# Two decoder layers on eight cores: a Silu gate and VectorE products in the first experts, the shared expert first, quartered scores, and the latent core in the attention

## The chip, the cores and the metric

One Trainium2 chip, eight cores. Each core runs the same program on its own eighth of the batch: 16 of the 128 sequences, 64 tokens each, 128 features, so 1024 tokens per core. No core waits for another. The metric is the device time of the slowest core, in microseconds. The engines are TensorE (PE; its weight loads are PEld), VectorE (DVE), ScalarE (ACT), GpSimd (POOL) and SyncE (SP, which issues the transfers).

## The reference

Two pre-norm layers, each with attention, a second mixing step and experts. The change touches the first layer and the preparation of the second.

```python
# layer 0, attention (16 heads of 8 features, 64 keys)
scores = einsum('bhqd,bhkd->bhqk', Q, K) / sqrt(8) + 0.3 * log(mask + 1e-6)
x = x + (softmax(scores) @ V) @ Wo + bo
x = x + q * scan(0.9 * r + ctx * ctx)          # q = layernorm(x)
# layer 0, experts: 8 routed (top 2 of a softmax) and one shared
def swiglu(h):
    g, l = minimum(h[..., ::2], 7.0), clip(h[..., 1::2], -7.0, 7.0)
    return g * sigmoid(1.702 * g) * (l + 1.0)
y = einsum(swiglu(h1 * h3), w2) + b2            # h1, h3 = xt @ w1, xt @ w3, plus biases
x = x + einsum('te,etd->td', cw, y) + shared
# layer 1, attention with latent matrices of rank 64
head_mats = 0.5 * (core + core.T) / 16 + head_residual - head_residual.mean(0)
att = softmax(causal((latent @ head_mats) @ latent.T / 8))
```

## The kernel before

Everything is float32. Tokens stand in 8 tiles of 128 (TILE), and in two halves of 512. `first_layer` writes one program per engine. After a straight head (norm of the rows, projections, spreading of the keys) each engine runs `at_ticks`: for each tick, its stages in the order of the list, each with (first tick, count, function). An engine executes strictly in that order and waits at semaphores, so a stage that is late holds up all that stands behind it.

**Head and attention (ticks 0 to about 11).** `spread_keys` writes `kblock`, in `key_memory`: for each of 16 heads a copy of the keys times a column of `head_mask` that is zero outside the head's 8 rows. Per half of the tokens 16 copies of 128x512 are needed, shared between DVE (L735), ACT (L965) and POOL (L394) by BY_DVE, BY_ACT and BY_POOL; `scores` (L523) of a half waits for all of them. `scores(i)` is 4 matmuls of 512 columns over all 128 rows, in two column tiles (`tile_position=(0, b * S)`). Then tile i goes `add_bias` and row maximum on DVE (L743, L745), `shift` on POOL (L400), `exponentials` (L980), `turn_weights` (PE L535), `evacuate_weights` (L985), `weigh_values` (L546), `normalise` (L749, L751), output projection (L573), `residual` and `cross` (L770 to L780) with two norms that POOL inverts, and `front`, which turns the normed rows and splits them in a high part and a low part for the matmuls of the experts.

**Experts (ticks 11, BODY, to 31).** There are 18 bodies: 9 experts (EX) for each half. Expert m on tick 11 + m:

- PE `hidden_products`: 4 products of three passes each (L43, L44, L45), into 4 banks. Banks of a pair are written again only once ACT and DVE have read them (`first_ready`, `product_ready`).
- ACT `body`: first factor plus bias (L1031 twice). DVE `products`: second factor times first (L831 twice), then the two clamps (L835 gate, L836 linear).
- ACT `tangents` (L1040) and `shift_linear` (L1023: half of l + 1); DVE `gate` (L843); POOL `multiply` (L432). g * sigmoid(1.702 g) is made as half of g times (1 + tanh).
- Three ticks later PE `outputs` (L636), ACT `weigh` (L1054, four times, by the routing weight `cw`), and POOL `add` into the rows (L440) a tick after that. The bias of the down projection is an output of its own.

The routing runs beside: `gate_logits` (PE L592), `route_scores`, `route_exponentials`, `route_pick` and `route_mix` (DVE L792 to L822), at ticks 11, 12, 13 and 14 for the first half and 16 to 19 for the second. Expert order is 0 to 7, then the shared one with weight 1.

**Preparation of layer two.** `combine` (11 steps on POOL from tick 14) makes the head matrices; `latent_products`, `latent_high`, `latent_low` turn them to `w_high` and `w_low` (PE, DVE, DVE); `measure_next`, `normalise_next`, `evacuate_next`, `part_next` (all DVE) norm the first half for layer two; `ask` makes its first products at ticks 29 and 30, and `queries_next` copies them out. Layer two (`second_layer`) starts after a barrier; the change leaves its instructions as they are.

## Time and profile before

| | before |
|---|---|
| device time, runs | 420.21, 422.03, 430.92 us; median 422.03 |
| profiled execution | 420.7 us; span of its slowest core 418.9 us (cores 415.2 to 418.9) |
| first layer | 0 to 190 us (head to 22, attention to 83, experts to 188, barrier) |
| second layer | 190 to 418.9 us |
| busy share of the span | PE 86%, DVE 75%, ACT 53%, POOL 49% |
| DVE in the experts' stage, 83 to 178 us | busy 85.25 of 95 us |

The page of the profile gives for each engine its busy time, then rows by line. "Idle before" is the time an engine stood before the instructions of a group, with what ended it. A matmul record is one pass; a float32 matmul leaves two records. PE's records overlap, so its cadence is the distance between starts and not the length of a record. The granted clock is a share of 2.4 GHz: 1.00 is 2.4 GHz, 0.50 is 1.2 GHz. The chain of what ended last goes back only to the barrier at 190 us, so the first layer is read from the timeline.

### The profile page before, as it was taken

The page shows a single profiled execution, that of the slowest core. Times are in us where ns is not written, and L with a number is a line of the kernel's source. Part 1 is how long each engine was busy: PE and PEld are TensorE (multiplying, and loading weights), DVE is VectorE, ACT ScalarE, POOL GpSimd, SP SyncE. Part 2 cuts the span into 40 slices and gives each one's busy share as a digit, 9 for nine tenths or more (in the row PEclk, how much of TensorE's full clock was granted, in tenths as well). Part 3 has the DMA queues.
Part 4 walks back from the last instruction along what each step waited for, and adds up shares of the span by engine and source line. Part 5 has one row for each costly group of instructions (what it writes and reads, how often), then busy time and mean ns, then how long its engine had stood idle before and what let it go on. Part 6 is the DMA issues. An engine that isn't in the chain of part 4 may idle for free.

```text
span 418.9 us, 8105 instructions; the slowest of 8 cores (415.2 to 418.9 us)
## 1 busy us (share of the span) xinstructions
PE 359.2 (86%) x2888; PEld 289.0 (69%) x2888; DVE 314.7 (75%) x639; ACT 221.9 (53%) x430; POOL 204.8 (49%) x268
## 2 busy tenths in 40 slices
PE   1787697696797997977988988998999999999995
PEld 0333456565586776766877767887987888888884
DVE  4769779659899999965898656978987447765454
ACT  3826656458585677663446973633565555222220
POOL 4648649734397567662866851753873131000000
PEclk9989998689898999998999999999999999999999
DMA  7400000320000000006200000300020110000000
GB/s 170 155 2 1 2 3 0 133 67 0 2 1 2 1 0 2 1 2 223 82 2 2 3 0 2 104 0 2 2 100 2 50 52 1 2 0 2 27 0 25
DMA packets 4601, 12.82 MB, mean 31 GB/s; under 512 B 1289, under 2 KB 1426, under 8 KB 4434
## 3 DMA queue, kind: packets, MB, share of 16 engines
q1 hardware_dynamic: 4562, 12.32, 9.3%
q8 instruction: 23, 0.38, 0.4%
q14 instruction: 16, 0.13, 0.1%
HBM read 11.79 MB, written 0.52 MB: 29 GB/s over the span
## 4 chain that ended last, share of the span: by engine, by line
PE 33%; DVE 13%; issue 4%; POOL 3%; ACT 2%; DVEq 0%; POOLq 0%; ACTq 0%
PE two_bank L1632 6%; PE two_bank L43 5%; PE two_bank L45 5%; PE two_bank L44 5%; PE two_bank L1582 3%; PE two_bank L1532 2%; DVE two_scored L1685 1%; PE two_bank L1546 1%; PE two_bank L1557 1%; DVE two_ptx_low L1775 1%; DVE two_scored L1758 1%; POOL two_scored L1312 1%; DVE two_top L1687 1%; PE two_bank L1420 1%; DVE two_feed_memory L177 1%
## 5 line engine op out<-in xcount | busy, mean ns | idle before, releaser
L43 PE MATMUL one_bank<-kept_xnT_high,one_up_high 128*128 128x512 f32 x72 | 32.0, 444 | 12.9 <-DVE one_key_memory L831 11.8
L2009 ACT ACTIVATE kept_qT<-two_bank 128x512 f32<-128x512 f32 x32 | 19.0, 597 | 45.3 <-PE two_bank L45 45.3
L1835 DVE TENSOR_TENSOR kept_qT<-two_bank,kept_qT 128x512 f32<-128x512 f32 x32 | 21.8, 690 | 22.0 <-PE two_bank L45 19.8
L432 POOL TENSOR_TENSOR one_key_memory<-one_key_memory 128x512 f32<-128x512 f32 x17 | 22.5, 1325 | 24.0 <-DVE one_key_memory L843 21.7
L1031 ACT ACTIVATE one_key_memory<-one_bank,one_up_b 128x512 f32<-128x512 f32 x36 | 24.6, 691 | 17.8 <-PE one_bank L45 12.0
L1632 PEld LDWEIGHTS two_bank<-two_key_memory,kept_qT 128*128 128x128 f32 x256 | 30.6, 192 | 1.4 <-issue 0.3
L1632 PE MATMUL two_bank<-two_key_memory,kept_qT 128*128 128x128 f32 x256 | 31.2, 276 | 0.2 <-DVE kept_x L1848 0.2
L831 DVE SCALAR_TENSOR_TENSOR one_key_memory<-one_bank,one_up_b,one_key_memory 128x512 f32<-128x512 f32 x36 | 25.5, 742 | 7.4 <-PE one_bank L45 5.5
L44 PE MATMUL one_bank<-kept_xnT_low,one_up_high 128*128 128x512 f32 x72 | 30.6, 425 | 0.0
L45 PE MATMUL one_bank<-kept_xnT_high,one_up_low 128*128 128x512 f32 x72 | 30.5, 423 | 0.0
L43 PEld LDWEIGHTS one_bank<-kept_xnT_high,one_up_high 128*128 128x128 f32 x72 | 14.8, 205 | 18.1 <-issue 13.0
L43 PE MATMUL two_bank<-kept_xnT_high,two_up_high 128*128 128x512 f32 x64 | 26.5, 414 | 0.0
L1054 ACT ACTIVATE one_key_memory<-one_bank,one_cw 128x128 f32<-128x128 f32 x72 | 20.3, 365 | 10.6 <-DVE one_cw L822 6.1
L45 PE MATMUL two_bank<-kept_xnT_high,two_up_low 128*128 128x512 f32 x64 | 25.2, 393 | 0.0
L400 POOL TENSOR_TENSOR early_scored<-early_scored,one_top 128x1024 f32<-128x1024 f32 x8 | 16.9, 2113 | 16.8 <-DVE one_top L745 16.8
L44 PE MATMUL two_bank<-kept_xnT_low,two_up_high 128*128 128x512 f32 x64 | 25.0, 391 | 0.0
L440 POOL TENSOR_TENSOR kept_x<-one_key_memory,kept_x 128x512 f32<-128x512 f32 x18 | 24.1, 1340 | 0.3
L523 PE MATMUL one_bank<-one_key_memory,early_q_all 128*64 128x512 f32 x64 | 17.8, 681 | 7.4 <-DVE early_scored L743 4.0
L1337 POOL TENSOR_TENSOR two_scored<-two_scored,two_top 128x1024 f32<-128x1024 f32 x8 | 15.2, 1904 | 10.9 <-DVE two_top L1761 10.9
L1344 POOL TENSOR_TENSOR two_e<-two_e,two_inv 128x1024 f32<-128x1024 f32 x8 | 15.2, 1904 | 10.9 <-DVE two_inv L1768 10.9
L1312 POOL TENSOR_TENSOR two_scored<-two_scored,two_top 128x1024 f32<-128x1024 f32 x8 | 15.5, 1939 | 9.5 <-DVE two_top L1687 9.5
L636 PEld LDWEIGHTS one_bank<-one_down_memory,one_key_memory 128*128 128x128 f32 x144 | 18.2, 191 | 2.5 <-issue 1.5
(342 smaller groups left out, 1060.3 us busy)
## 6 DMA issues: line engine op xcount, KB each, us to landing
one_up<-in_up SPq DMA_DIRECT2D x3, 768.0 KB, 8.7
two_ao_memory<-in_up SPq DMA_DIRECT2D x4, 512.0 KB, 4.6
two_key_memory<-in_down SPq DMA_DIRECT2D x1, 1024.0 KB, 4.7
one_down_memory<-in_down SPq DMA_DIRECT2D x1, 576.0 KB, 5.7
kept_x<-in_x SPq DMA_DIRECT2D x2, 256.0 KB, 5.9
one_r_memory<-in_ctxT SPq DMA_DIRECT2D x1, 512.0 KB, 8.0
two_causal<-in_causal SPq DMA_DIRECT2D x1, 512.0 KB, 5.2
two_feed_memory<-in_ctx SPq DMA_DIRECT2D x1, 512.0 KB, 6.4
```

Of the source, the lines that this page charges most:

```text
L43: pe.matmul(out, w_high, m_high, start=True, stop=False)
L44: pe.matmul(out, w_high, m_low, start=False, stop=False)
L45: return pe.matmul(out, w_low, m_high, start=False, stop=True)
L432: pool.tensor_tensor(hidden[:, m % R, :], gated[:, m % R, :], prod[:, m % R, 1, :], ALU.mult).then_inc(hidden_ready, 1)
L440: pool.tensor_tensor(rows, weighed[:, n % RING], rows, ALU.add).then_inc(added, 1)
L831: dve.scalar_tensor_tensor(out=prod[:, m % R, hf, :], in0=bank[:, H_BANK + 2 * hf + 1, :], scalar=up_b[:, ei, 2 * hf + 1:2 * hf + 2], in1= ...
L1031: act.activation(first[:, m % R, hf, :], bank[:, H_BANK + 2 * hf, :], ACT.Identity, bias=up_b[:, ei, 2 * hf:2 * hf + 1]).then_inc(first_re ...
L1054: last = act.activation(weighed[:, n % RING, j, :], product[:, j, :], ACT.Copy, scale=cw[:, s * JT + j, y:y + 1])
L1312: pool.tensor_tensor(by_head(scored[:, i % 2, :]), by_head(scored[:, i % 2, :]), wide(top[:, i % 2, :]), ALU.subtract).then_inc(shifted_re ...
L1632: last = pe.matmul(bank[:, EXPERT_BANK + m % 2, at], hidden[:, m % RING, c, at], down[:, m % E, c, :], start=(c == 0), stop=(c == 1))
L1835: dve.tensor_tensor(hidden[:, m % RING, hf, :], bank[:, H_BANK + 2 * hf + 1, :], first[:, m % RING, hf, :], ALU.mult)\
L2009: act.activation(first[:, m % RING, hf, :], bank[:, H_BANK + 2 * hf, :], ACT.Silu).then_inc(first_ready, 1)
```

## The change

1. **Scores in quarters.** `head_mask` has 8 columns, each good for head n in the rows of the lower 64 partitions and head n + 8 in the upper ones. `kblock` halves: 8 copies per half of the tokens, not 16. The 4 matmuls of `scores` each read 64 rows and write 64, at the four corners of the array.
2. **Gate.** ACT computes Silu(1.702 g) in one activation; the factor 1/1.702 goes into the routing weights, and the bias row is multiplied back. DVE's `multiply` makes (l + 1) times the gate in one operation. `tangents`, `shift_linear`, DVE's `gate` and POOL's `multiply` are gone.
3. **Shared expert first**, and the first half's routing earlier: logits, scores and exponentials ahead of the first expert in tick 11, `route_pick` in tick 11, `route_mix` in tick 12.
4. **Latent core.** `latent_w` is loaded before the context; `combine` has 8 steps, at ticks 2 to 4; the core is added by PE (a second matmul in each `latent_products`).
5. **Norm of layer two on ScalarE**: `normalise_next`, `evacuate_next` and `latent_high` go from DVE to ACT.

```diff
-        BY_DVE, BY_ACT, BY_POOL = (range(0, 4), range(4, 7), range(0, 3), range(3, 6)), \
-            (range(7, 8), range(8, 9), range(6, 8), range(8, 10)), (range(9, 13), range(13, H), range(10, 13), range(13, H))
-        COMBINE, LATENT, NEXT, ASK = BODY + 3, BODY + 9, BODY + EX + ADD_LATER, BODY + 2 * EX
+        BY_DVE, BY_ACT, BY_POOL = (range(0, 2), range(2, 3), range(0, 2), range(2, 3)), \
+            (range(3, 4), range(4, 5), range(3, 4), range(4, 5)), (range(5, 6), range(6, HP), range(5, 6), range(6, HP))
+        COMBINE, LATENT, NEXT, ASK = 2, BODY + 9, BODY + EX + ADD_LATER, BODY + 2 * EX
...
+            sp.dma_start(kept.latent_w[:, :], io["latent_w"][:, :]).then_inc(latent_in, 16)
...
-                pool.tensor_tensor(hidden[:, m % R, :], gated[:, m % R, :], prod[:, m % R, 1, :], ALU.mult).then_inc(hidden_ready, 1)
...
-                        last = pe.matmul(s_ps[b * S:(b + 1) * S, hf * ST:(hf + 1) * ST], q_all[:, at],
-                                         kblock[:, hf * HP:(hf + 1) * HP, at], start=True, stop=True, tile_position=(0, b * S))
+                        rows = slice(hf * S, (hf + 1) * S)
+                        last = pe.matmul(s_ps[b * S:(b + 1) * S, hf * ST:(hf + 1) * ST], q_all[rows, at],
+                                         kblock[rows, :, at], start=True, stop=True, tile_position=(hf * S, b * S))
...
+                pe.matmul(bank[:, NEXT_BANK, :], basis, core[:, None, :].broadcast_to([LR, HP, LR]), start=False, stop=True).then_inc(latent_done, 1)
...
-                dve.scalar_tensor_tensor(out=gated[:, m % R, :], in0=tanh[:, m % R, :], scalar=1.0, in1=prod[:, m % R, 0, :],
-                                         op0=ALU.add, op1=ALU.mult).then_inc(gated_ready, 1)
+                dve.scalar_tensor_tensor(out=hidden[:, m % R, :], in0=prod[:, m % R, 1, :], scalar=1.0, in1=gated[:, m % R, :],
+                                         op0=ALU.add, op1=ALU.mult).then_inc(hidden_ready, 1)
...
-                act.activation(tanh[:, m % R, :], prod[:, m % R, 0, :], ACT.Tanh, scale=ALPHA / 2).then_inc(tanh_ready, 1)
+                act.activation(gated[:, m % R, :], prod[:, m % R, 0, :], ACT.Silu, scale=ALPHA).then_inc(gated_ready, 1)
```

On VectorE, here is what stands from the last `normalise` of the attention to the second expert. Before, the logits of the first half are read (L792, L793) after expert 0's products and tile 7's residual, and the rest of the routing comes two ticks later:

```order
L751 TENSOR_TENSOR early_angle_memory<-one_bank,one_inv 128x128
L831 SCALAR_TENSOR_TENSOR one_key_memory<-one_bank,one_up_b,one_key_memory 128x512 x2
L835 TENSOR_SCALAR one_key_memory<-one_key_memory 128x512
L836 TENSOR_SCALAR one_key_memory<-one_key_memory 128x512
```

```order
L792 TENSOR_REDUCE one_mx<-one_bank 128x4
L793 TENSOR_TENSOR one_shifted<-one_bank,one_mx 128x32
L831 SCALAR_TENSOR_TENSOR one_key_memory<-one_bank,one_up_b,one_key_memory 128x512 x2
```

In the changed kernel the same place reads (L780 is now the maximum of the logits, L820 the product, L824 and L826 the clamps, L787 to L793 the picking):

```order
L739 TENSOR_TENSOR early_angle_memory<-one_bank,one_inv 128x128
L780 TENSOR_REDUCE one_mx<-one_bank 128x4
L781 TENSOR_TENSOR one_shifted<-one_bank,one_mx 128x32
L820 SCALAR_TENSOR_TENSOR one_key_memory<-one_bank,one_up_b,one_key_memory 128x512 x2
L824 TENSOR_SCALAR one_key_memory<-one_key_memory 128x512
L826 TENSOR_SCALAR one_key_memory<-one_key_memory 128x512
```

The logits' two reads moved ahead of expert 0's products, and the picking follows in the same tick. On ScalarE, experts 6 and 7 with the exponentials of the second half's routing between them read before (L1031 first factor, L1040 tangent, L1023 linear part, L1013 exponential, L1054 weighing):

```order
L1031 ACTIVATE one_key_memory<-one_bank,one_up_b 128x512 x2
L1040 ACTIVATE one_key_memory<-one_key_memory 128x512
L1023 ACTIVATE one_key_memory<-one_key_memory 128x512
L1013 ACTIVATE one_ex<-one_shifted 128x32
L1054 ACTIVATE one_key_memory<-one_bank,one_cw 128x128 x4
L1031 ACTIVATE one_key_memory<-one_bank,one_up_b 128x512 x2
L1040 ACTIVATE one_key_memory<-one_key_memory 128x512
L1023 ACTIVATE one_key_memory<-one_key_memory 128x512
```

and now (L995 first factor, L1003 Silu, L981 exponential, L1017 weighing):

```order
L995 ACTIVATE one_key_memory<-one_bank,one_up_b 128x512 x2
L1003 ACTIVATE one_key_memory<-one_key_memory 128x512
L981 ACT_TABLE_LOAD
L981 ACTIVATE one_ex<-one_shifted 128x32
L1017 ACTIVATE one_key_memory<-one_bank,one_cw 128x128 x4
L995 ACTIVATE one_key_memory<-one_bank,one_up_b 128x512 x2
L1003 ACT_TABLE_LOAD
L1003 ACTIVATE one_key_memory<-one_key_memory 128x512
```

One activation of two is gone from each expert, and two table loads have come in. A third stands before the first Silu, and a fourth at the start of layer two.

## Rows read from the trace of the kernel before

**Rows 1.** Windows by stage: us, busy by engine, then granted clock, DMA share, GB/s.
```profile
22.00:83.00 61.00, 48.16 (x455) 29.09 (x455) 48.06 (x91) 33.24 (x58) 39.60 (x50) 0.87 0.07 24
83.00:178.00 95.00, 81.11 (x396) 64.80 (x397) 85.25 (x161) 64.20 (x153) 58.72 (x72) 0.94 0.03 8
```

**Rows 2.** Windows of TensorE: stretch, busy (records), granted clock, DMA share, GB/s.
```profile
50.80:54.20 3.40, 3.40 (x13) 0.56 0.00 0
320.00:400.00 80.00, 78.66 (x498) 1.00 0.06 18
```

**Rows 3.** Timeline, TensorE: start, length, line, operation, tiles, records, wait before.
```profile
5.64 1.99 PE L483 MATMUL one_bank<-early_angle_memory,one_tpms 64*64 64x512 f32 x8 [5.64 <-DVE early_angle_memory L709]
10.46 1.08 PE L493 MATMUL one_bank<-one_project_w,early_pt_memory 128*128 128x128 f32 x4 [2.83 <-ACT early_pt_memory L179]
18.07 0.66 PE L493 MATMUL one_bank<-one_project_w,early_pt_memory 128*128 128x128 f32 x4
50.81 3.39 PE L523 MATMUL one_bank<-one_key_memory,early_q_all 128*64 128x512 f32 x8
56.44 1.92 PE L523 MATMUL one_bank<-one_key_memory,early_q_all 128*64 128x512 f32 x8
```

**Rows 4.** Timeline, copying of keys (GpSimd, ScalarE, VectorE) and one wait.
```profile
15.51 6.38 POOL L394 TENSOR_SCALAR one_key_memory<-one_down_memory,one_project_w 128x512 f32<-128x512 f32 x7 [1.50 <-DVE one_down_memory L723]
19.72 0.71 ACT L965 ACTIVATE one_key_memory<-one_down_memory,one_project_w 128x512 f32<-128x512 f32 x1
...
38.56 4.89 DVE L735 TENSOR_SCALAR one_key_memory<-one_down_memory,one_project_w 128x512 f32<-128x512 f32 x6
54.25 1.23 DVE L743 TENSOR_TENSOR early_scored<-one_bank,early_bias 128x1024 f32<-128x1024 f32 x1 [2.64 <-PE one_bank L523]
...
59.86 1.23 DVE L743 TENSOR_TENSOR early_scored<-one_bank,early_bias 128x1024 f32<-128x1024 f32 x1
```

**Rows 5.** Groups of instructions, 83 to 178 us: busy, mean ns, idle before.
```profile
L835 DVE TENSOR_SCALAR one_key_memory<-one_key_memory 128x512 f32<-128x512 f32 x18 | 15.7, 874 | 0.6
L836 DVE TENSOR_SCALAR one_key_memory<-one_key_memory 128x512 f32<-128x512 f32 x18 | 11.4, 636 | 0.0
L432 POOL TENSOR_TENSOR one_key_memory<-one_key_memory 128x512 f32<-128x512 f32 x16 | 21.1, 1321 | 22.1 <-DVE one_key_memory L843 21.7 <-issue 0.2
L43 PE MATMUL one_bank<-kept_xnT_high,one_up_high 128*128 128x512 f32 x72 | 32.0, 444 | 12.9 <-DVE one_key_memory L831 11.8 <-POOL kept_xnT_low L420 1.2
```

**Rows 6.** Timeline, VectorE and GpSimd: expert 9, then expert 11.
```profile
139.55 1.41 DVE L831 SCALAR_TENSOR_TENSOR one_key_memory<-one_bank,one_up_b,one_key_memory 128x512 f32<-128x512 f32 x2
...
141.34 0.42 DVE L836 TENSOR_SCALAR one_key_memory<-one_key_memory 128x512 f32<-128x512 f32 x1
142.27 0.68 DVE L848 CAST kept_w_high<-one_bank 128x512 fp32r<-128x512 f32 x1
...
149.58 1.52 DVE L836 TENSOR_SCALAR one_key_memory<-one_key_memory 128x512 f32<-128x512 f32 x1
149.46 1.36 POOL L440 TENSOR_TENSOR kept_x<-one_key_memory,kept_x 128x512 f32<-128x512 f32 x1
```

**Rows 7.** Timeline: ScalarE's table load, TensorE's output group.
```profile
30.33 1.28 ACT L980 ACT_TABLE_LOAD   x1
120.04 1.05 PE L636 MATMUL one_bank<-one_down_memory,one_key_memory 128*128 128x128 f32 x8
```

**Rows 8.** Timeline: first and last product on VectorE, nine steps of TensorE.
```profile
86.23 0.75 DVE L831 SCALAR_TENSOR_TENSOR one_key_memory<-one_bank,one_up_b,one_key_memory 128x512 f32<-128x512 f32 x1 [3.99 <-PE one_bank L45]
176.22 1.40 DVE L831 SCALAR_TENSOR_TENSOR one_key_memory<-one_bank,one_up_b,one_key_memory 128x512 f32<-128x512 f32 x2
...
90.67 0.40 PE L45 MATMUL one_bank<-kept_xnT_high,one_up_low 128*128 128x512 f32 x1
92.77 0.40 PE L45 MATMUL one_bank<-kept_xnT_high,one_up_low 128*128 128x512 f32 x1
```

**Rows 9.** Timeline, VectorE: the last product of the last expert.
```profile
180.80 1.76 DVE L884 TENSOR_TENSOR one_key_memory<-one_key_memory 128x512 f32<-128x512 f32 x1 [1.19 <-POOL one_key_memory L432]
```

163 lines of the change are left out of this document (73 added, 90 removed).

## The prediction, written before the changed kernel ran

> **What bounds the kernel now.** I read the windows by stage first. Layer two (190 us to the end) runs the same instructions after the change, so only the first 190 us can move, and the forecast leaves the 228.9 us behind them alone. In the attention [rows 1] no engine is full: TensorE 48.2 and VectorE 48.1 us of 61, at a mean granted clock of 0.87. In the experts' stage [rows 1] VectorE is busy for 85.25 of 95 us and TensorE for 81.1.
>
> Then the timeline of VectorE in the attention. It has few gaps. It stands 2.64 us for a group of scores at 54.25, and spends 4.89 us on six copies of keys from 38.56 on [rows 4]; the next addition of scores follows at 59.86 [rows 4] with no gap between, 5.6 us per tile, and so it goes on to the end of the attention. Ahead of all that, the first scores wait for GpSimd's seven copies, which end at 15.51 + 6.38 = 21.89 us [rows 4].
>
> Then the groups of the experts' stage. TensorE's idle time, 11.8 us, is ended by VectorE's product [rows 5]: VectorE is the bound. Its clamps are the odd rows. The linear clamp takes 0.42 us when GpSimd stands and 1.52 us when a GpSimd add of 1.36 us runs beside it [rows 6]; over the stage the two clamps average 874 and 636 ns [rows 5]. GpSimd makes one product of 1.32 us [rows 5] and one add of 1.36 [rows 6] per expert. An expert without GpSimd beside it takes VectorE 142.27 - 139.55 = 2.72 us [rows 6]; the mean distance from the first to the last expert's products is (176.22 - 86.23) / 17 = 5.3 us [rows 8].
>
> **The change part by part.**
>
> *Copies of keys.* GpSimd does 3 of its 7 first copies: 15.51 + 3 x 0.91 = 18.2. ScalarE still does two, the second ending at 19.72 + 0.71 = 20.43 [rows 4], and is now the last. The first scores start 21.89 - 20.43 = 1.5 us earlier. VectorE's six copies at 38.56 become three, on its own path: 4.89 / 2 = 2.4 us.
>
> *Scores in quarters.* The trace has no quarters for the scores, but the mask sums at 5.64 are four matmuls of 64x64x512 at the four corners: 1.99 us for eight records [rows 3]. Which clock was that? The same four turns of 128x128 take 1.08 us at 10.46 and 0.66 us at 18.07 [rows 3], so I read the first microseconds as 1.2 GHz, and a quartered group as 1.99 us at that level and about 1.03 at 2.4 GHz. Now a group takes 1.92 and 3.39 us at the two levels [rows 3]; the second stood at a granted clock of 0.56, mostly 1.2 GHz [rows 2]. The gain per group is 0.9 or 1.4 us, and it counts only where VectorE waits for it: groups 0 and 1 (projections and scores alone fill TensorE there), 1.8 us, and group 5, 1.4 us of the 2.64 us wait. For the other five VectorE is late anyway, so they give nothing. Bounds from both sides: if the mask sums ran at 2.4 GHz, quarters save nothing (1.99 for 1.92); if they saved all of the wait, group 5 gives 2.4.
>
> *Latent core in the attention.* Eight small GpSimd steps come to ticks 2 to 4. GpSimd stands 61 - 39.6 = 21.4 us of that stage [rows 1]. Each step is no larger than a 128x512 pass of 1.3 us [rows 5], so together between 0 and 10.6 us; the operands are 64 partitions and mostly a few hundred columns, so I take 5. Queued behind them are `shift` and the norms' inversions: a late shift makes the exponentials late, behind which ScalarE's copy for the output projection stands. They are needed a tick or two later; I charge 0.6 us. The transfer of `latent_w` now stands ahead of the context; the context is needed only after the first maximum. Sum of the attention: 1.5 + 2.4 + 1.8 + 1.4 - 0.6 = 6.5 us.
>
> *Experts on VectorE.* Its count of passes per expert stays five (its gate product becomes the final one), but GpSimd's product is gone, and with it half the collisions. Without any, the clamps would be 2 x 0.42; they cost 18 x (0.45 + 0.22) = 12 us more than that, and some narrow routing operations collide too, so about 16 to 18 us in all. Half gone is 9. The two latent copies, the two copies out of the turned rows (0.68 us each, rows of that kind in [rows 6]) and four norm passes go to ScalarE: about 5.5. VectorE: 85.25 - 9 - 5.5 = 71 us.
>
> *Experts on TensorE.* Nine steps take 92.77 - 90.67 = 2.10 us [rows 8], 0.233 each, so twelve take 2.80; an output group takes 1.05 and some 0.95 in sequence [rows 7]. That is 3.75 per expert, 67.5 for 18. Turns, logits and the latent products (one matmul more each) add about 7: a floor of 74.5 at 2.4 GHz. The upper bound is what it is busy now, plus the second latent matmul: 81.1 + 1.7 = 82.8 [rows 1], which holds the present slow stretches. So TensorE becomes the bound. Nearest to it is layer two's stage, where TensorE is dense and is busy for 78.66 of 80 us at a granted clock of 1.00 [rows 2]. I take the middle with some stalls where VectorE has routing besides (two ticks of 4.5 us against 3.75) and a slow start: 83 us against 95, a gain of 12 us, between 8 and 17.
>
> *Routing and the shared expert.* ScalarE's first weighing waits for the routing weights of the first half; the shared expert needs none, and the weights come two ticks earlier. This is inside the 12 us. The logits ahead of expert 0 delay it by about 0.8 us and are missing later: nothing.
>
> *Gate on ScalarE.* Two passes of about 0.5 us in sequence become one. Norm, latent and turned rows add some 4 us; ScalarE has 95 - 64.2 = 31 us of slack [rows 1]. Silu and the routing's exponential need different tables: three more loads of 1.28 us in this stage [rows 7], 3.8 us together, one before the first Silu and two around the second half's exponential. I charge at most 0.7 us of TensorE stall, inside the stalls above. With that cover gone all 3.8 would show. The fourth load is in the barrier of layer two, where ScalarE waits for TensorE anyway: nothing.
>
> The row says that a load costs its 1.28 us and no more. The Trainium skill (ScalarE: Activation LUTs, What ACT_TABLE_LOAD costs) puts a drain of about 1.38 us behind each load, 2.66 us a switch. By the skill's figure the three switches would be 8.0 us of ScalarE and not 3.8, a rule that speaks against this change. The trace disagrees: the exponential behind the load of 30.33 begins at 31.63.
>
> *Tail.* The last product waits 1.19 us for GpSimd and takes 1.76 [rows 9] where an undisturbed one takes about 0.7. TensorE's last questions wait for VectorE's copies behind it, but the last outputs and adds bound the end as well: I take 1 us of the 2.3.
>
> Sum: 6.5 + 12 + 1 = 19.5 us. Against the profiled execution's own 420.7 us that is 401.2; the median of the runs is 422.0, 1.3 above it. I forecast 401.
>
> **The rivals.**
>
> *VectorE stays the bound.* The adds remain, and each can still stop a clamp for its full 1.36 us [rows 6]. If the remaining 16 adds do what both passes did, only the moved 5.5 us and some routing leave VectorE: the stage gives 7, not 12, and the time is 406. Against it: 2.72 + 1.1 is still only about 3.75. The Trainium skill (SBUF — State Buffer, Who interferes with whom) calls the port that VectorE shares with GpSimd an exclusive lock held for a whole instruction; by that rule, the trace's 0.42 against 1.52 agrees.
>
> *Quarters don't overlap as I read them.* The mask sums' granted clock would have been full. Then 3.2 us of the attention go: 404. If quarters ran one behind the other, a group would take 3.4 us, eight groups 12 us more of TensorE, about 411.
>
> *Table loads exposed.* All three on TensorE's path: 3.8 us, 405.
>
> *Clock in the attention.* TensorE has less to do per tile and may be granted 1.2 GHz for longer than now. A tile is about 4.5 us of TensorE at the full clock, 8 at half, against VectorE's 5.6: over six tiles 15 us, 416.
>
> *Slower: the clock in the experts' stage.* If expert bodies ran at 1.2 GHz, each would take 7.5 us and not 3.75. Five such bodies eat the 19.5 us; at eight of 18 the kernel is 2% slower than before; all 18 give 469. Now the mean clock of the stage is 0.94 [rows 1], and the gaps that stand ahead of its slow stretches should go.
>
> **How the numbers follow.** Forecast 0.60; VectorE stays the bound 0.15; quarters 0.10; loads 0.05; attention clock 0.03; slower 0.03; more than forecast (TensorE near its floor, 396) 0.04. The range 396 to 409 takes in the first four cases save the worst of quarters and about half of the last: it leaves out about 0.1. A difference of 2% (8.4 us, 413.6) is about what a measurement of this kernel tells from none. Faster holds all but the two clock cases and a rest of mishaps on several terms: 0.90; within 2%: 0.07; slower: 0.03.
>
> **What would show it.** Attention: a group of scores about 1.0 us at the full clock; the first one starting near 20.5; VectorE's first product near 80 and not at 86.23. Experts: no GpSimd product; products on VectorE 3.8 to 4.3 us apart; TensorE's idle time under 5 us; clamps averaging about 0.6 us; no wait of a weighing for the routing weights; three table loads of 1.28. Layer two as long as now, about 229 us. The prediction is wrong if the stage's distance stays near 5 us, or if the granted clock falls where TensorE now is dense.

## The result, and the profile after

| | before | changed |
|---|---|---|
| device time, median of its runs | 421.30 us | 408.81 us |
| profiled execution: time, span of its slowest core | 420.7, 418.9 us | 405.84, 404.1 us |
| span of the median core | 417.05 us | 401.65 us |
| VectorE's last addition of scores starts | 62.8 us | 57.45 us |
| VectorE's first expert product starts | 83.95 us | 79.55 us |
| from there to the last product (the stage) | 90.75 us | 79.45 us |
| from there to the end | 242.05 us | 242.65 us |

The ratio of the changed kernel to the one before is 0.9688, 95% interval 0.9650 to 0.9727: 13 us faster. The forecast was 401 us, from a gain of 19.5, and its range 396 to 409, so the measured 408.8 lies at the slow edge of the range. The times here and in the experiments are medians of all executions, and the ratios leave out those in which cores of one half of the chip ran at a lower clock (430.92 us before, 415.08 us changed). The last five lines are medians over the eight cores of the profiled execution; each core's value is the first or last start in its own row of the product, or of the addition. First such a row of the kernel before (core 5), then of the changed one (core 4): passes, shortest/median/longest in ns, first and last start.

```profile
L831 DVE SCALAR_TENSOR_TENSOR one_key_memory<-one_bank,one_up_b,one_key_memory x36: 734/742/752, 83.9 to 174.6; 128x512 f32<-128x512 f32 x36
```

```profile
L820 DVE SCALAR_TENSOR_TENSOR one_key_memory<-one_bank,one_up_b,one_key_memory x36: 734/744/754, 79.5 to 158.7; 128x512 f32<-128x512 f32 x36
```

From the page of the changed kernel (core 7, the slowest), the busy times, and then two windows of the same core, as in [rows 1]:

```profile
PE 354.4 (88%) x2892; PEld 289.6 (72%) x2892; DVE 293.2 (73%) x623; ACT 219.7 (54%) x416; POOL 171.6 (42%) x241
```

```profile
22.00:83.00 61.00, 49.59 (x472) 33.71 (x473) 48.11 (x90) 33.97 (x61) 42.07 (x61) 0.78 0.07 24
83.00:178.00 95.00, 85.59 (x446) 68.96 (x446) 76.18 (x165) 69.84 (x159) 35.11 (x47) 0.97 0.02 6
```

In the attention the granted clock of this core is 0.78, against 0.87 in [rows 1]. In the second stretch VectorE does 9 us less and TensorE 4.5 us more, but this stretch now reaches some 3 us into the second layer, so the two rows do not hold the same work. From the first product to the last, the same experts in both, core 4 reads before and then changed:

```profile
84.40:175.00 90.60, 77.21 (x385) 61.73 (x383) 84.19 (x159) 62.75 (x150) 56.08 (x65) 0.95 0.04 9
```

```profile
79.50:158.70 79.20, 72.09 (x376) 58.12 (x375) 65.93 (x149) 60.22 (x135) 29.53 (x39) 1.00 0.02 6
```

VectorE's share of the stage fell from 93% to 83% (84.2 to 65.9 us) and TensorE's rose from 85% to 91%. Over the eight cores VectorE is busy 84.1 to 84.3 us before and 63.9 to 66.0 after. So VectorE is no longer the fullest engine of the stage; TensorE is.

The groups of core 7 from 83 to 178 us (busy us, mean ns, idle before, what ended it), which answer to [rows 5]:

```profile
L820 DVE SCALAR_TENSOR_TENSOR one_key_memory<-one_bank,one_up_b,one_key_memory 128x512 f32<-128x512 f32 x36 | 25.8, 745 | 12.4 <-ACT one_key_memory L995 8.7 <-PE one_bank L45 3.6
L836 DVE SCALAR_TENSOR_TENSOR one_key_memory<-one_key_memory 128x512 f32<-128x512 f32 x18 | 16.9, 941 | 0.5 <-ACT one_key_memory L1003 0.5
L824 DVE TENSOR_SCALAR one_key_memory<-one_key_memory 128x512 f32<-128x512 f32 x18 | 9.4, 522 | 0.0
L826 DVE TENSOR_SCALAR one_key_memory<-one_key_memory 128x512 f32<-128x512 f32 x18 | 8.9, 494 | 0.0
```

The clamps (L824, L826) fell from 874 and 636 ns to 522 and 494. The new product (L836) averages 941 ns, against 701 in sliver_adds below, where GpSimd's adds are nearly gone. What VectorE waits for is new: 8.7 us for ScalarE's additions of the bias (L995). The waits of ScalarE and TensorE (us in total, times, longest) say where that begins:

```profile
ACT one_key_memory L995 <- PE one_bank L45: 9.8, 14, 1.8
ACT one_key_memory L1017 <- PE one_bank L622: 9.7, 9, 2.5
```

```profile
PE one_bank L43 <- DVE one_key_memory L820: 5.1, 5, 1.9
```

TensorE's wait for VectorE's product is down to 5.1 us from the 11.8 of [rows 5] (5.1 to 6.7 on the eight cores). TensorE is nearly full, and the three engines wait for each other in turn for what is left.

The timelines of scores, copies of keys and GpSimd's shift, then of table loads (start, length, line, tiles, wait before), core 7:

```profile
22.30 1.09 PE L509 MATMUL one_bank<-one_key_memory,early_q_all 64*64 64x512 f32 x8 [1.54 <-issue]
...
35.67 3.35 DVE L723 TENSOR_SCALAR one_key_memory<-one_down_memory,one_project_w 128x512 f32<-128x512 f32 x3
36.67 2.07 POOL L398 TENSOR_TENSOR early_scored<-early_scored,one_top 128x1024 f32<-128x1024 f32 x1
```

```profile
112.00 1.28 ACT L981 ACT_TABLE_LOAD   x1
113.29 0.23 ACT L981 ACTIVATE one_ex<-one_shifted 128x32 f32<-128x32 f32 x1
...
116.25 1.28 ACT L1003 ACT_TABLE_LOAD   x1
117.54 0.63 ACT L1003 ACTIVATE one_key_memory<-one_key_memory 128x512 f32<-128x512 f32 x1
```

A group of scores takes 1.09 us. On core 7 GpSimd's `shift` of 2.07 us starts while the three copies run; one of them takes 2.12 us, and together they take 3.35. So it is on cores 1 and 6. On the five others the last copy is nearly done when the shift starts, and the three take 1.63 us, as here on core 0, where the shift starts at 35.05:

```profile
33.73 1.63 DVE L723 TENSOR_SCALAR one_key_memory<-one_down_memory,one_project_w 128x512 f32<-128x512 f32 x3
```

### The profile page after: what moved, and what is told of

Its sections match the earlier page's. It is cut to its first block, busy times and chain, and to the rows that moved or that the text cites. A ratio compares the mean times of both kernels' runs of the same rounds, so it can differ in the third digit from the quotient of the medians.

```text
span 404.1 us, 8010 instructions; the slowest of 8 cores (401.4 to 404.1 us)
## 1 busy us (share of the span) xinstructions
PE 354.4 (88%) x2892; PEld 289.6 (72%) x2892; DVE 293.2 (73%) x623; ACT 219.7 (54%) x416; POOL 171.6 (42%) x241
## 4 chain that ended last, share of the span: by engine, by line
PE 34%; DVE 13%; issue 4%; POOL 3%; ACT 2%; DVEq 0%; POOLq 0%; ACTq 0%
PE two_bank L1610 7%; PE two_bank L43 5%; PE two_bank L45 5%; PE two_bank L44 5%; PE two_bank L1560 3%; PE two_bank L1510 2%; DVE two_scored L1663 1%; PE two_bank L1524 1%; PE two_bank L1535 1%; DVE two_ptx_low L1753 1%; DVE two_scored L1736 1%; POOL two_scored L1290 1%; DVE two_top L1665 1%; PE two_bank L1398 1%; DVE two_feed_memory L177 1%
## 5 line engine op out<-in xcount | busy, mean ns | idle before, releaser
L43 PE MATMUL one_bank<-kept_xnT_high,one_up_high 128*128 128x512 f32 x72 | 31.1, 432 | 5.2 <-DVE one_key_memory L820 5.1
L820 DVE SCALAR_TENSOR_TENSOR one_key_memory<-one_bank,one_up_b,one_key_memory 128x512 f32<-128x512 f32 x36 | 25.8, 745 | 12.4 <-ACT one_key_memory L995 8.7
L995 ACT ACTIVATE one_key_memory<-one_bank,one_up_b 128x512 f32<-128x512 f32 x36 | 24.3, 694 | 11.5 <-PE one_bank L45 9.8
L45 PE MATMUL one_bank<-kept_xnT_high,one_up_low 128*128 128x512 f32 x72 | 29.6, 411 | 0.0
L44 PE MATMUL one_bank<-kept_xnT_low,one_up_high 128*128 128x512 f32 x72 | 29.6, 411 | 0.0
L1017 ACT ACTIVATE one_key_memory<-one_bank,one_cw 128x128 f32<-128x128 f32 x64 | 18.2, 367 | 10.0 <-PE one_bank L622 9.7
L1826 DVE SCALAR_TENSOR_TENSOR kept_x<-two_bank,two_cw,kept_x 128x128 f32<-128x128 f32 x64 | 17.9, 343 | 1.9 <-PE two_bank L1610 1.6
L622 PE MATMUL one_bank<-one_down_memory,one_key_memory 128*128 128x128 f32 x144 | 19.1, 277 | 0.0
```

The lines of the kernel that those rows point to most:

```text
L43: pe.matmul(out, w_high, m_high, start=True, stop=False)
L44: pe.matmul(out, w_high, m_low, start=False, stop=False)
L45: return pe.matmul(out, w_low, m_high, start=False, stop=True)
L622: last = pe.matmul(bank[:, EXPERT_BANK + n % 2, at], hidden[:, m % R, at], down[:, y, :], start=True, stop=True)
L820: dve.scalar_tensor_tensor(out=prod[:, m % R, hf, :], in0=bank[:, H_BANK + 2 * hf + 1, :], scalar=up_b[:, ei, 2 * hf + 1:2 * hf + 2], in1= ...
L995: act.activation(first[:, m % R, hf, :], bank[:, H_BANK + 2 * hf, :], ACT.Identity, bias=up_b[:, ei, 2 * hf:2 * hf + 1]).then_inc(first_re ...
```

## The experiments

The first kernel is the kernel before with one part of the change; all others are the changed kernel with one or more edits. In the cuts from their code, "..." stands for what is left out. Each profile gives the same five numbers (us): medians over the eight cores, with the slowest core beside them. Ratios are to the kernel before, on the same chip.

| kernel | last score addition | first product | stage | median core | slowest core | time | ratio (interval) |
|---|---|---|---|---|---|---|---|
| attention_alone | 55.55 | 76.7 | 90.9 | 410.85 | 415.4 | 418.1 | 0.9934 (0.991 to 0.9957) |
| product_gpsimd | 56.6 | 78.7 | 78.0 | 399.8 | 404.7 | 405.5 | 0.9645 (0.9586 to 0.9704) |
| norm_vector | 56.3 | 79.2 | 81.7 | 404.6 | 406.5 | 408.1 | 0.9686 (0.9626 to 0.9747) |
| sliver_adds | 56.95 | 79.9 | 76.9 | 401.15 | 408.1 | 408.5 | 0.9692 (0.9631 to 0.9754) |
| gate_before | 56.1 | 78.3 | 81.3 | 404.6 | 410.5 | 410.9 | 0.9758 (0.9702 to 0.9814) |
| routing_late | 58.35 | 79.45 | 83.5 | 405.5 | 407.1 | 408.7 | 0.9692 (0.9663 to 0.972) |
| latent_behind | 57.45 | 79.7 | 79.25 | 401.35 | 402.8 | 405.8 | 0.9651 (0.9602 to 0.9699) |
| clock_fill | 57.35 | 78.25 | 79.65 | 400.15 | 402.4 | 405.2 | 0.9626 (0.9579 to 0.9673) |
| combine_late | 55.65 | 78.05 | 80.85 | 403.2 | 407.1 | 408.8, one run | |
| gate_and_norm | 57.0 | 79.15 | 82.15 | 404.7 | 406.6 | 408.4, one run | |
| gate_norm_routing | 57.55 | 78.7 | 89.8 | 411.45 | 414.0 | 415.8, one run | |
| both_parts | 57.4 | 78.85 | 78.45 | 401.05 | 402.5 | 404.3 | 0.9595 (0.9566 to 0.9624) |

The stage's length varies by 0.4 to 2.4 us between the cores of a profile, in ten of the fourteen by 1.3 or less, and only single cores stand apart; times of the same kernel lie up to 5 us apart. So the parts of the stage are priced by its length, and the time only says what the slowest core makes of it. The two numbers before the stage are looser: in the eight profiles whose attention is that of the changed kernel (all but attention_alone, combine_late, gate_norm_routing and the two with a fill) the median of the last addition lies between 56.1 and 58.35 us, but the earliest core of each between 55.8 and 56.2. Where the attention is compared, the earliest cores are the finer measure.

**The attention part alone**, in the kernel before:

```diff
-                for hf in range(2):
-                    for b in range(2):
-                        at = slice(i * TILE + b * S, i * TILE + (b + 1) * S)
-                        last = pe.matmul(s_ps[...], q_all[:, at], kblock[:, hf * HP:(hf + 1) * HP, at], ..., tile_position=(0, b * S))
+                for b in range(2):
+                    at = slice(i * TILE + b * S, i * TILE + (b + 1) * S)
+                    for hf in range(2):
+                        rows = slice(hf * S, (hf + 1) * S)
+                        last = pe.matmul(s_ps[...], q_all[rows, at], kblock[rows, :, at], ..., tile_position=(hf * S, b * S))
...
```

> The kernel before with one part of the change: half as many copies of keys and scores in quarters; all else stays. On the median core the changed kernel starts its last addition of scores 5.4 us earlier (57.4 against 62.8) and VectorE's first expert product 4.4 us earlier (79.55 against 84.0). Theory: this part gives the whole 5.4 us and later loses none of it, because the 0.9 us between the two numbers are the logits that the changed kernel puts ahead of expert 0: first product at about 78.6, experts' stage as long as before (90.8 us from the first to the last product), span of the median core about 411.7, time about 416. Rival: the part gives less alone, because part of the 5.4 us came from elsewhere (the latent weights' earlier load, the start); then the span is above 413.5.

The first product came at 76.7 us, 7.3 earlier than before, more than the theory's 5.4; the stage kept its length (90.9 us). The gain can be read tile by tile. On the earliest core before and here, VectorE's eight additions of scores start at 23.4, 29.5, 33.8, 41.0, 44.3, 50.2, 55.8, 61.4 us and at 21.0, 26.6, 30.9, 34.8, 38.8, 43.5, 49.1, 54.7. So 2.3 us are won ahead of the first tile, 0.5 at the second, 3.3 at the fourth (the copies of keys), and 0.6 more by the sixth. The median core gained 6.2 us. The time gained 2.4: in the executions that the ratio compares the slowest core spans 415.4 to 416.6 us at a mean clock of 0.932 to 0.955, in the kernel before 417.5 to 421.6, mostly near 418.7, at 0.951 to 0.967. A window of core 4 (slowest), then of core 2 (stretch, busy PE, PEld, DVE, ACT, POOL, granted clock):

```profile
36.00:50.00 14.00, 11.61 (x112) 6.75 (x113) 10.67 (x16) 7.97 (x12) 8.15 (x8) 0.76 0.01 1
...
36.00:50.00 14.00, 11.98 (x160) 7.97 (x158) 11.56 (x23) 10.53 (x17) 10.16 (x13) 1.00 0.01 2
```

The core at 1.00 makes 160 records in this stretch, the one at 0.76 makes 112 and is 6 us behind at the first product (82.4 against 76.2). One such core among eight sets the time.

**The product back on GpSimd**, one pass fewer on VectorE:

```diff
+                pool.tensor_tensor(hidden[:, m % R, :], gated[:, m % R, :], prod[:, m % R, 1, :], ALU.mult).then_inc(hidden_ready, 1)
...
-                if m:
-                    multiply(m - 1)
...
+                act.activation(prod[:, m % R, 1, :], prod[:, m % R, 1, :], ACT.Copy, bias=1.0, scale=1.0).then_inc(linear_ready, 1)
```

> The changed kernel with the product of gate and linear half back on GpSimd; the gate stays Silu and ScalarE adds the one to the linear half, so VectorE has four passes per expert and not five. Theory of the prediction (collisions): the product costs VectorE some 0.5 us of stretched clamps per expert and saves it a pass of 0.73, so VectorE is no busier than in the changed kernel, while ScalarE has 9 us more; the stage stays within 3 us of its 79.3, clamps average 0.8 us again. Rival: the trip over GpSimd itself (1.3 us in the chain from products to outputs, and the lock) was what made the stage long: 8 to 11 us longer than in the changed kernel, as before.

78.0 us: the theory's number holds and the rival falls. Taking the product away from GpSimd did not shorten the stage. Core 4, from the first product to the last:

```profile
78.00:156.00 78.00, 72.52 (x381) 58.66 (x379) 62.31 (x133) 67.16 (x152) 48.63 (x54) 1.00 0.02 6
```

The 16 final products that fall into this stretch took VectorE 13.4 us in the changed kernel and are gone here, but it is busy for only 3.6 us less (62.3 against 65.9). The two clamps average 709 and 690 ns, against 522 and 494 in the changed kernel, and its other operations take longer too. So a product on GpSimd costs VectorE most of the pass that it saves. Of the 3.6 us left the stage shows 1.4.

**Norm and copies back on VectorE** (`latent_high`, `normalise_next` and `evacuate_next` as before):

```diff
...
-                     (BODY + LATER, 2 * EX, weigh), *each((LATENT, LATENT + 2), latent_high), (NEXT + 1, 2, normalise_next),
+                     (BODY + LATER, 2 * EX, weigh),
...
```

> The changed kernel with the next layer's norm, the two high halves of the latent product and the two copies of turned rows back on VectorE. Theory of the prediction: 5.5 us come back onto VectorE, of which the part in the second half, where TensorE is the bound, is hidden: 2 to 4 us slower. Rival (ScalarE is the engine that is late now, VectorE waits 8.7 us for it): no slower, up to 2 us faster.

The stage is 2.2 us longer, the median core 3.0 us: as the theory had it. ScalarE's own lateness is not what decides.

**GpSimd's adds cut to a sliver** (2 of 128 columns; the sums of the others are left out, so the result is not the reference's):

```diff
-                    pool.tensor_tensor(rows, weighed[:, n % RING], rows, ALU.add).then_inc(added, 1)
+                    pool.tensor_tensor(rows[:, :, 0:2], weighed[:, n % RING, :, 0:2], rows[:, :, 0:2], ALU.add).then_inc(added, 1)
```

> The changed kernel whose GpSimd adds only 2 of 128 columns of each expert's output to the rows; what is left out is the rest of those sums, the order and the waits stay. It prices the collisions that are left. Theory: in the first half, where VectorE is the bound, 7 adds of 1.36 us each stretch one pass by about 1.1 us, in the second half TensorE hides them: 4 to 7 us faster than the changed kernel, clamps down to 0.42 us. Rival: TensorE bounds the whole stage already, under 2 us.

The stage is 2.5 us shorter: less than the theory's 4 to 7, more than the rival's 2. The time did not fall (408.5 against 408.8 us): in the profile the slowest core was 7 us above the median one. Core 4 from 78 to 165 us:

```profile
L820 DVE SCALAR_TENSOR_TENSOR one_key_memory<-one_bank,one_up_b,one_key_memory 128x512 f32<-128x512 f32 x36 | 26.0, 746 | 15.5 <-ACT one_key_memory L995 13.0 <-PE one_bank L45 2.4
L836 DVE SCALAR_TENSOR_TENSOR one_key_memory<-one_key_memory 128x512 f32<-128x512 f32 x18 | 12.5, 701 | 0.4 <-ACT one_key_memory L1003 0.4
```

The product falls from 941 to 701 ns and the clamps to 428 and 436, 7.0 us less work in all. VectorE's waits for ScalarE grow to 13.0 us, from 9.6 on the same core of the changed kernel: of the 7.0 us taken off VectorE the stage gains 2.5, and most of the rest comes back as waiting.

**The whole gate as before** (tanh, a fifth VectorE pass, the shift, and the product on GpSimd):

```diff
-                act.activation(gated[:, m % R, :], prod[:, m % R, 0, :], ACT.Silu, scale=ALPHA).then_inc(gated_ready, 1)
+                act.activation(gated[:, m % R, :], prod[:, m % R, 0, :], ACT.Tanh, scale=ALPHA / 2).then_inc(tanh_ready, 1)
...
+                dve.scalar_tensor_tensor(out=gated[:, m % R, :], in0=gated[:, m % R, :], scalar=1.0, in1=prod[:, m % R, 0, :], ...)
```

> The changed kernel with the whole gate as before: tanh on ScalarE, a fifth pass on VectorE, the shift on ScalarE, the product on GpSimd; routing, shared expert, norm and attention stay changed. With four passes and the product on GpSimd the stage took 78.0 us from the first to the last product, with five passes and none on GpSimd 79.3. Theory (a pass and the GpSimd product's collisions cost VectorE about the same, and each by itself is carried by the slack): together they make VectorE the bound again, 5 x 0.7 plus 1.0 of stretching plus the norm's part = 4.9 us an expert in both halves: stage 84 to 88 us, time 5 to 8 us above the changed kernel. Rival (the gate was never what made the stage long, the routing was): under 2 us longer.

1.9 us longer. The theory's stage of 84 to 88 us was wrong, and the rival's "under 2 us" holds. But the 1.9 us are a sum of two parts with opposite signs. This kernel differs from product_gpsimd only in the gate: tanh and one VectorE pass more in place of Silu. There the stage took 78.0 us and here it takes 81.3, so the Silu is worth 3.3 us, and moving the product to VectorE, the other half of the change to the gate, costs 1.4.

**Routing at its old ticks, first weighing waiting for it:**

```diff
-                    if y == 1:
+                    if y == 0:
                         act.wait_ge(cw_ready, s + 1)
...
-            at_ticks(dve, (4, NT, normalise), *each(LOGITS[:1], route_scores), (BODY, 2 * EX, products), ...
+            at_ticks(dve, (4, NT, normalise), (BODY, 2 * EX, products), ..., *each(LOGITS, route_scores), *each(LOGITS[:1], route_pick, 2),
```

> The changed kernel with the first half's logits, exponentials, choice and weights at their ticks of before, and the first expert's weighing (still the shared one) waiting for the routing weights, as in the kernel before. Theory: the first product of VectorE comes 0.9 us earlier (its logits stood ahead of it), and the stage grows by the wait of the first weighing, 2 to 5 us; in sum 1 to 4 us slower. Rival: the early routing is worth nothing, since the same narrow passes stand on VectorE in either place: 1 us faster to no difference.

The stage is 4.1 us longer, the largest single price. The wait of the first weighing for the routing weights, which no core of the changed kernel has, is 3.3 us in the row of core 2 and 2.3 to 3.3 on the eight cores; in the kernel before (core 0, second fence) it was 6.1 us, as on every core there:

```profile
ACT one_key_memory L1014 <- DVE one_cw L810: 3.3, 1, 3.3
```

```profile
ACT one_key_memory L1054 <- DVE one_cw L822: 6.1, 1, 6.1
```

The first product did not come 0.9 us earlier (79.45): this profile's last addition of scores was itself 0.9 us later than the changed kernel's. From one to the other it is 21.1 us, against 22.1 with the logits ahead. So the early routing costs 1.0 us ahead of the stage and saves 4.1 in it, 3.1 us in sum.

**Latent products behind the outputs on TensorE:**

```diff
-                     ..., *each((LATENT, LATENT + 2), latent_products), (NEXT + 3, 1, turn_next), (BODY + LATER, 2 * EX, outputs),
+                     (NEXT + 3, 1, turn_next), (BODY + LATER, 2 * EX, outputs), *each((LATENT, LATENT + 2), latent_products),
```

> The changed kernel with the two latent products moved behind the tick's expert outputs on TensorE. In the changed kernel they and four more passes stand between the hidden products and the outputs for which ScalarE's weighing waits, and VectorE waits for ScalarE next. Theory (ScalarE is late because of that order): VectorE's waits for ScalarE fall by 3 to 4 us at two places, stage 78 us in place of 79.3, 1 to 2 us faster. Rival: the waits move to the latent copy (which ScalarE then makes later), no difference within 0.5 us on the median core.

79.25 us, no difference: the rival. On core 4, from 78 to 165 us, ScalarE's wait of the weighing for the outputs fell from 8.8 to 3.6 us, and 2.1 us came back at the latent copy and 1.5 at the additions of the bias. The median of its times is 3 us lower than the changed kernel's, with the same stage and the same median core, which shows how far a few runs carry.

**Idle work on TensorE in the attention:**

```diff
+            def fill(tick):
+                if tick in (1, 2):
+                    pe.wait_ge(k_ready, 2)
+                    at = R_BANK
...
+                pe.matmul(bank[:, at, 0:256], ident, project_w[:, 0:256], start=True, stop=True)
...
-                     (4, JT, turn_outputs), (2, NT, turn_weights), ...
+                     (0, 11, fill), (4, JT, turn_outputs), (2, NT, turn_weights), ...
```

> The changed kernel with idle work on TensorE in the attention: two 128x256 products of constants, which nobody reads, in each of the ticks 1, 2, 4 to 6 and 8 to 10. The cores of a run differ in the attention alone: a core whose granted clock falls to 0.5 there from tick 3 on starts its experts at 82 to 87 us, the others at 78 to 79, and the time is that of the slowest. Theory (TensorE's gaps in the attention let its clock fall, and the change made more gaps): with the gaps filled fewer stretches at 0.5 stand between 22 and 78 us, the slowest core starts its experts within 2 us of the median core, and the time falls by 2 to 4 us. Rival (the clock falls whatever TensorE does, or the gaps that matter are others): the spread stays, and the fill costs up to 3 us.

The first product came 1.3 us earlier on the median core and at 80.6 on the slowest (82.4 in the changed kernel). The slowest core is 2.35 us behind the median one there, not within the theory's 2. The cores' mean clocks are 0.966 to 0.983, against 0.953 to 0.974. The granted clock of each core from 57 to 78 us:

| kernel | core 0 | 1 | 2 | 3 | 4 | 5 | 6 | 7 | median |
|---|---|---|---|---|---|---|---|---|---|
| before | 0.91 | 0.76 | 0.76 | 0.80 | 0.95 | 0.77 | 0.77 | 0.79 | 0.78 |
| attention_alone | 0.76 | 0.63 | 0.60 | 0.67 | 0.91 | 0.63 | 0.76 | 0.60 | 0.65 |
| changed | 0.61 | 0.82 | 0.76 | 0.64 | 0.80 | 0.50 | 0.81 | 0.66 | 0.71 |
| clock_fill | 0.90 | 0.86 | 0.87 | 0.94 | 0.86 | 0.68 | 0.92 | 0.74 | 0.87 |
| both_parts | 0.67 | 0.70 | 0.90 | 0.84 | 0.92 | 0.75 | 0.88 | 0.86 | 0.85 |

In the nine other profiles of changed kernels without the fill the median is 0.58 to 0.70. The kernel before stands some 5 us earlier in its work at these times, so its row is only a rough match; the others match closely. Work that nobody needs raised the clock, on most cores and in both profiles that have it, and the attention part seems to have lowered it. In the stretch from 36 to 57 us the medians are 1.00 before, 0.91 changed and 0.92 with the fill, and there the late cores stand out: in nine of the eleven profiles with the new attention and without the fill, one to three cores are at 0.68 to 0.78, and in eight of these nine the latest core at the first product is one of them, 2.0 to 7.0 us behind the median one. The kernel before has none under 0.92, the two with the fill none under 0.84; neither has the changed kernel's own profile, whose slowest core already starts its first addition of scores 1.9 us late. That the fill also narrows the spread of the cores is less certain: over this kernel's four runs the slowest core stands 1.5 to 5.2 us above the median one, in three runs of the changed kernel 2.5 to 5.2, and the two intervals of the ratio still overlap.

**The latent core back in the experts' ticks:**

```diff
-        COMBINE, LATENT, NEXT, ASK = 2, BODY + 9, ...
+        COMBINE, LATENT, NEXT, ASK = BODY + 3, BODY + 9, ...
```

> The changed kernel with GpSimd's eight steps of the latent core moved from tick 2 back to the experts' ticks (14 on), and nothing else. The attention part alone started the last addition of scores at 55.6 us and the first product at 76.7 on the median core; the changed kernel at 57.4 and 79.55, of which 0.95 are the logits. Theory: the other 1.9 us are the price of these eight steps in the attention (the prediction charged 0.6): the last addition of scores comes at about 55.6, the first product at about 77.7, VectorE's copies of keys take 0.8 us each again and not 1.1, and in the experts' stage the steps cost VectorE under 1 us. Rival: the copies of keys and the last addition stay where they are in the changed kernel, and the 1.9 us are cores at a lower clock.

The last addition of scores came at 55.65, as forecast, and the first product at 78.05. But the medians overstate the difference of 1.8 us to the changed kernel. On the earliest core of each profile the last addition starts at 54.6 or 54.7 us in the three kernels without these steps in the attention (attention_alone, combine_late, gate_norm_routing) and at 55.8 to 56.2 in the ten with them: 1.2 us. It arises where the prediction looked for it, at a late `shift`. GpSimd, the changed kernel (core 2), then this one (core 0):

```profile
40.98 0.72 POOL L435 TENSOR_TENSOR kept_sums<-kept_sums 64x256 f32<-64x256 f32 x1
41.78 0.45 POOL L436 TENSOR_TENSOR kept_sums<-kept_sums 64x128 f32<-64x128 f32 x1
42.31 0.32 POOL L437 TENSOR_TENSOR kept_mean<-kept_sums 64x64 f32<-64x64 f32 x1
42.59 1.90 POOL L398 TENSOR_TENSOR early_scored<-early_scored,one_top 128x1024 f32<-128x1024 f32 x1
```

```profile
41.38 1.90 POOL L398 TENSOR_TENSOR early_scored<-early_scored,one_top 128x1024 f32<-128x1024 f32 x1 [0.80 <-DVE one_top L733]
```

The shift starts 1.2 us later behind the steps, and the additions of scores from the seventh on start 1.2 us later too. The three copies of keys took 1.6 us on six of this kernel's cores and 3.35 on two, in the changed one on five and three, so the steps are not what stretches them and that part of the theory is wrong. The stage grew by 1.4 us, not by under 1: the move into the attention is worth about nothing either way.

**Gate and norm together:**

> The changed kernel with two parts undone at once: the whole gate as before and the norm, latent and turned copies back on VectorE. One by one they cost the stage 1.9 and 2.2 us, the routing 4.1: 8.2 of the 11.4 us by which the change shortens it. Theory (VectorE saturates: each part alone leaves slack in the other engines, together they don't): the stage is 86 to 87 us, 7 to 8 more than the changed kernel's 79.4, so that with the routing's 4 the sum is right. Rival (the parts add up, and the missing 3 us belong to something not undone yet, such as the order of the two clamps): 83.5 us.

```diff
-                act.activation(gated[:, m % R, :], prod[:, m % R, 0, :], ACT.Silu, scale=ALPHA).then_inc(gated_ready, 1)
+                act.activation(gated[:, m % R, :], prod[:, m % R, 0, :], ACT.Tanh, scale=ALPHA / 2).then_inc(tanh_ready, 1)
...
+                next_apply(dve, lambda t: kept.xn[:, t, :], row, k, next_ready, vector=True)
```

These are the edits of gate_before and norm_vector. The stage is 82.15 us, below the theory's 86 to 87 and below the rival's 83.5: together the two cost 2.7 and not 4.1 us. VectorE did not saturate by these two.

**Four parts together**, which adds the edits of routing_late and combine_late:

> The changed kernel with four parts undone at once: the whole gate, the norm and copies on VectorE, the routing at its old ticks with the first weighing waiting for it, and the latent core's steps in the experts' ticks. Alone they cost the stage 1.9, 2.2, 4.1 and 1.4 us, gate and norm together 2.7 and not 4.1. What is left of the change is the attention part, the order of shared and routed experts and the order of the two clamps. Theory (the parts add up, and something not named yet is worth the rest): 79.45 + 2.7 + 4.1 + 1.4 = 87.6 us, 3.2 short of the kernel before. Rival (they share one resource, VectorE, and cost more together than apart once the routing is late): 90 to 91 us, as in the kernel before.

```diff
-                    if y == 1:
+                    if y == 0:
                         act.wait_ge(cw_ready, s + 1)
...
-        COMBINE, LATENT, NEXT, ASK = 2, BODY + 9, ...
+        COMBINE, LATENT, NEXT, ASK = BODY + 3, BODY + 9, ...
```

89.8 us. The rival was nearer (90 to 91): together the four cost 10.35 us where 2.7, 4.1 and 1.4 would make 8.2. Here the first weighing waits 6.1 us for the routing weights again (6.0 to 6.1 on the eight cores), and not the 3.3 of routing_late:

```profile
ACT one_key_memory L1046 <- DVE one_cw L821: 6.1, 1, 6.1
```

The routing's weights come from narrow passes that stand among VectorE's wide ones, so a heavier VectorE would make them later. The 2.8 us by which the two waits differ is near the 2.2 by which the four parts exceed their sum. I take the one for the cause of the other, which is argued and not shown: no run took it apart. The last 1 us (order of experts and clamps) was not tried.

**The two edits that helped, in one kernel** (product_gpsimd and clock_fill):

> The changed kernel with the two edits that took something off it: the product of gate and linear half back on GpSimd (its stage was 78.0 us, against 79.4) and the idle work on TensorE in the attention (its middle core started the experts at 78.25, its slowest at 80.6, against 79.55 and 82.4). Theory: the two act in different stages and add up: first product at 77.5, stage 78.1, slowest core within 3 us of the median core, time near 403, ratio to before 0.957. Rival: the first product and the slowest core are set by chance from run to run, and only the stage's 1.4 us are real: time 406 to 407.

```diff
+                     (0, 11, fill), (4, JT, turn_outputs), (2, NT, turn_weights), ...
...
+                     ... (0, NT, shift), (BODY + 1, 2 * EX - 1, multiply), ...
```

404.3 us, ratio 0.9595 (0.9566 to 0.9624), below the changed kernel's interval. The stage is 78.45 us; the first product came later (78.85) than the 77.5 expected. The time lies between the theory's 403 and the rival's 406 to 407, and the ratio that the theory gave, 0.957, lies in the interval. In its six runs the slowest core is 1.3 to 3.2 us above the median one, in product_gpsimd's four 1.6 to 6.8. It is faster than the kernel before and than the changed kernel; the interval also overlaps those of product_gpsimd and clock_fill, so that it beats each of these is not shown.

## Why the prediction came out as it did

**Attention, forecast 6.5 us: 4.4.** The sum for copies and quarters was right: 7.3 us alone, against 7.1 without the latent core. Its terms were less so. Read by tiles on the earliest cores, the start and the first group gave 2.3 us (forecast 1.5 + 0.9), the second group 0.5 (0.9), the copies 3.3 (2.4) and the sixth tile 0.6 (1.4), so part of the agreement in the sum is luck. "4.89 / 2 = 2.4" halved a stretch in which one copy took 2.12 us beside GpSimd's shift; with three copies most cores avoid most of that overlap. A group takes 1.09 us at the full clock (forecast 1.03). The step that failed most clearly is "I charge 0.6 us" for the latent core. Its mechanism, a late shift, is what the traces of combine_late and the changed kernel show, but it costs 1.2 us on the earliest cores and 1.8 between the two medians (57.45 against 55.65). The eight steps themselves take 3.9 us, near the 5 that the prediction took for them. The other is "The logits ahead of expert 0 ... nothing": 1.0 us is paid in front of the stage, and what comes back comes back in the stage.

**Experts, forecast 12 us: 11.3.** The size was right, and so was most of the reason. In stretches that hold the same work (83 to 178 us before, 75.3 to 159.6 changed, core 0) VectorE falls from 85.25 to 66.9 us, more than the forecast "VectorE = 71 us", and TensorE from 81.1 to 77.6. "TensorE becomes the bound" holds: it is busy 92% of the stage (91 to 93% on the eight cores) at a granted clock of 0.97 to 1.00. Three steps were off. The distance of "3.8 to 4.3 us" was not reached: it is 79.45 / 17 = 4.7, and the forecast's own 90 - 12 = 78 us would have given 4.6, so that sign contradicted its sum. The routing wait, which the prediction put "inside the 12 us" without a price, is the largest part, 4.1 us alone, 3.1 after what the early logits cost. And no step foresaw that VectorE would wait 8.7 us for ScalarE. "Half gone is 9" held for the clamps, which fell by 18 x (874 + 636 - 522 - 494) ns = 8.9 us, though each add of GpSimd now stretches the product, 18 x (941 - 701) ns = 4.3 us. But taking GpSimd's product away is not what shortened the stage: with it on GpSimd the stage is no longer.

**Table loads: as forecast.** The exponential starts 1.29 us after its load does, the Silu likewise; VectorE waited 0.50 us for that Silu. By the 2.66 us a switch that the Trainium skill gives (ScalarE: Activation LUTs, What ACT_TABLE_LOAD costs) my estimate is that the exponential would have begun at 112.00 + 2.66 = 114.7 us; it began at 113.29, so the trace does not bear this figure out here.

**Tail, forecast 1 us: none.** The rest after the last product of first and second factor grew by 0.6 us, in a number that lies between 242.0 and 244.3 us over all profiles. The wait for GpSimd's product, 1.19 us, is gone, but the last product of an expert still takes 1.79 us and not 0.7, beside an add of GpSimd.

**From the median core to the time.** On the median core the gain is 15.4 us, near 4.4 + 11.3 - 0.6 (medians need not add up exactly), where the forecast had 6.5 + 12 + 1. The time fell by 13. The prediction set its sum against one profiled execution and did not ask how the eight cores would spread. In 24 of the 26 executions of the kernel before that were compared with the experiments, the slowest core stood at most 2.7 us above the median one (1.85 in the profiled one); in the three of the changed kernel it stands 2.5, 4.8 and 5.2 above it. This is the rival "clock in the attention", which had a chance of 0.03 and a price of 15 us on all cores. What came is smaller: from 57 to 78 us the median clock fell from 0.78 to 0.71, and in most profiles with the new attention single cores fell further from 36 us on and came up to 7 us late; since the slowest counts, one is enough. The rival's reason, that TensorE has less to do per tile, fits from both sides: attention_alone has a median clock of 0.65 in the later stretch, and the added work raised it to 0.87. Why one core falls and another does not stays open.

**The rivals.** "VectorE stays the bound" (406 us) and "Table loads exposed" (405) come nearer to 408.8 than the forecast's 401 does, but not by their mechanisms: the stage shortened by 11.3 us and not by 7, and VectorE waited 0.50 us for a Silu. "Quarters don't overlap" falls with the 1.09 us of a group; its worst case, "about 411", does not follow from its own terms either, since 401 + 3.2 + 12 is 416. The range held 408.8 because these rivals had stretched it on the slow side, not because of what came; that is luck.

## What to carry to other kernels

On several cores, forecast the median core and then the slowest: a part that lightens TensorE in a stage with gaps can win 6 us on the median core and 2.4 us in time. Price parts by the length of their stage over all cores, not by a few times. Look for one long wait of a late result (here the routing weights) before counting collisions between VectorE and GpSimd, and expect parts that feed the same wait not to add up. Compare stretches that hold the same work, not the same microseconds, when a change moves the start of a stage. Take a change apart further when its price is small: the 1.9 us of the gate were 3.3 won and 1.4 lost.

## What the runs showed of the hardware

Four 64x64x512 float32 products at the four corners take 1.09 us at the full clock, where four of 128x64x512 took 1.92 [rows 3]. Eight cores that run the same program differ by up to 8.2 us at the first product (78.7 and 86.9 us in sliver_adds), with mean clocks of 0.957 and 0.938. Two otherwise useless products per tick raised the cores' median granted clock in the stretch from 57 to 78 us from 0.71 to 0.87 (0.85 in both_parts). A 128x512 copy of keys on VectorE took 0.48 us at the shortest and 2.12 us where a 2.07 us operation of GpSimd started beside it. An add of GpSimd per expert stretched VectorE's 128x512 product from 701 to 941 ns on average.
